# Layer 0 of a two-layer recurrent MoE model: the next tile's projection in six pieces between expert pairs, and a tile's end moved into the next tile

## What was changed

The projection of tile t+1 becomes a transposition ahead of pair 6 and six pieces ahead of pairs 9 to 14. They go through a PSUM bank of their own; the expert slots have three banks (one each for gate, up and router weight) instead of four. Tile t-1's last two down matmuls come ahead of pair 1 of tile t, its sum is copied ahead of slot 6, and its transposition and gate come ahead of pair 3; their buffers are parts of `zs` instead of the activation ring. The transposed router weights of tile t+1 are made at the end of tile t. Several places in the order change: the previous tile's output products on GpSimd from pair 9 to 7 and VectorE's sums of them from step 9 to 10; the preparation products from pair 18 to 21 and their sums from step 18 to 20; the coefficients from step 21 to 24 and the vectors made with them from pair 26 to 28.

```diff
-        yt = act_g[:, 0, :]
-        g_out = act_u[:, 0, :].rearrange("p (s c) -> p s c", s=NS)
+        yt = zs[:, 0, 0:TOK]
+        g_out = zs[:, 1, 0:TOK].rearrange("p (s c) -> p s c", s=NS)
...
-        LN_AT, ROUTE_AT = {(0, 0): 0, (0, 1): 1, (1, 0): 2, (3, 0): 3, (4, 0): 4, (4, 1): 5, (7, 0): 6}, 11
-        POST_AT, SUM_AT, COEF_AT = (9, 12), 18, 21
-        PROJECT_PAIR, NORM_SLOT, INPUT_SLOT = 8, 12, 51
-        POST_SLOT, KEY_SLOT = 39, 66
-        POST_PAIRS, PREP_PAIRS = (9, 17), (18, 26)
+        LN_AT, ROUTE_AT = {(0, 0): 0, (0, 1): 1, (1, 0): 2, (3, 0): 3, (4, 0): 4, (4, 1): 5, (6, 1): 6}, 11
+        POST_AT, SUM_AT, COEF_AT = (10, 13), 20, 24
+        NORM_SLOT, INPUT_SLOT, POST_SLOT, KEY_SLOT = 12, 60, 39, 78
+        POST_PAIRS, PREP_PAIRS = (7, 17), (21, 28)
+
+        SIDE, SUM = 3, 4
+        TAIL_PAIR, Y_SLOT, G_PAIR, XT_PAIR = 1, 6, 3, 6
+        UNITS_AT = (9, 10, 11, 12, 13, 14)
+        UNITS = len(UNITS_AT)
+        WIDE = 512
+        REST = ZW - WIDE
...
+                    if later and s == 1:
+                        store_gate(t - 2)
+                    sp.wait_ge(s_zc, t * UNITS + (s + 3))
                     for b in range(BS):
+                        if later and (s, b) == (0, 1):
+                            sp.wait_ge(s_po, (t - 1) * POST)
...
-                        pool.tensor_tensor(hid[:, p % 2, :], hid1[:, :], c, ALU.mult).then_inc(s_h, 1)
+                        pool.tensor_tensor(hid[:, (p + par) % 2, :], hid1[:, :], c, ALU.mult).then_inc(s_h, 1)
...
+            def project(t, par, k, side):
+
+                bank = pb[:, side, :]
+                if k < 0:
+                    act.wait_ge(s_xt_ps, t + 1)
+                    act.activation(xt_hi[par][:, :], bank, ACT.Copy).then_inc(s_xth, 1)
+                    return
+                act.wait_ge(s_zp, t * UNITS + (k + 1))
+                if k == 0:
+                    act.wait_ge(s_zst, t * (16 * NS * BS))
+                    act.activation(zs[:, 0:3, WIDE:ZW], bank[:, 0:3 * REST].rearrange("p (s c) -> p s c", s=3), ACT.Copy).then_inc(s_zc, 1)
+                elif k == 1:
+                    act.activation(zs[:, 3, WIDE:ZW], bank[:, 0:REST], ACT.Copy).then_inc(s_zc, 1)
+                    act.activation(scores, bank[:, 256:512].rearrange("p (s e) -> p s e", s=NS), ACT.Sigmoid).then_inc(s_sc, 1)
+                else:
+                    act.activation(zs[:, k - 2, 0:WIDE], bank, ACT.Copy).then_inc(s_zc, 1)
+
+            def gate_sums(t):
+
+                act.wait_ge(s_dn, (t + 1) * (PAIRS + 1))
+                act.wait_ge(s_zst, (t + 2) * (16 * NS * BS))
+                act.activation(yt, pb[:, SUM, :], ACT.Copy).then_inc(s_y, 1)
+
+            def gate_out(t):
+                act.wait_ge(s_g_ps, t + 1)
+                act.activation(g_out, pb[:, SIDE, :].rearrange("p (s c) -> p s c", s=NS), ACT.Silu).then_inc(s_g, 1)
+
+            def router_weights(t):
+                act.wait_ge(s_cwt_ps, t + 1)
+                act.activation(cwt[:, :], pb[:, SIDE, :], ACT.Copy).then_inc(s_cwt, 1)
...
+                    if not first and r == Y_SLOT:
+                        gate_sums(t - 1)
+                    if not first and r == 3 * G_PAIR:
+                        gate_out(t - 1)
+                    if ahead and r == 3 * XT_PAIR:
+                        project(t + 1, 1 - par, -1, SIDE)
+                    if ahead and what == 0 and p in UNITS_AT:
+                        if p == UNITS_AT[3]:
+                            act.wait_ge(s_gst, t * 16)
+                        project(t + 1, 1 - par, UNITS_AT.index(p), SIDE)
...
-                    act.activation(dst, pb[0:n, r % 4, :], ACT.Silu if what == 0 else ACT.Copy).then_inc(s_ev, 1)
-                act.wait_ge(s_dn, (t + 1) * (PAIRS + 1))
-                act.activation(yt, pb[:, 4, :], ACT.Copy).then_inc(s_y, 1)
-                act.wait_ge(s_g_ps, t + 1)
-                act.activation(g_out, pb[:, 0, :].rearrange("p (s c) -> p s c", s=NS), ACT.Silu).then_inc(s_g, 1)
+                    act.activation(dst, pb[0:n, what, :], ACT.Silu if what == 0 else ACT.Copy).then_inc(s_ev, 1)
+                if ahead:
+                    router_weights(t + 1)
...
+            def project(t, par, k, side):
+
+                bank = pb[:, side, :]
+                hi, lo = xt_hi[par], xt_lo[par]
+                sub = [slice(P * s, P * (s + 1)) for s in range(NS)]
+                if k < 0:
+                    pe.wait_ge(s_xn, t + 1)
+                    for s in range(NS):
+                        last = pe.transpose(bank[:, sub[s]], xn[:, s, :], ident[:, :])
+                    last.then_inc(s_xt_ps, 1)
+                    return
+                if k == 0:
+                    pe.wait_ge(s_xth, t + 1)
+                    pe.wait_ge(s_xtl, t + 1)
+                    for s in range(3):
+                        last = split3(bank[:, REST * s:REST * (s + 1)], hi[:, sub[s]], lo[:, sub[s]], wp_hi[:, WIDE:ZW], wp_lo[:, WIDE:ZW], first=(s == 0))
+                elif k == 1:
+                    split3(bank[:, 0:REST], hi[:, sub[3]], lo[:, sub[3]], wp_hi[:, WIDE:ZW], wp_lo[:, WIDE:ZW])
+                    for s in range(NS):
+                        last = split3(bank[:, 256 + E0 * s:256 + E0 * (s + 1)], hi[:, sub[s]], lo[:, sub[s]], wr_hi[:, :], wr_lo[:, :], first=False)
+                else:
+                    s = k - 2
+                    last = split3(bank, hi[:, sub[s]], lo[:, sub[s]], wp_hi[:, 0:WIDE], wp_lo[:, 0:WIDE])
+                last.then_inc(s_zp, 1)
...
+            def down(t, par, p):
+                n = P if p < PAIRS else F0
+                pe.wait_ge(s_h, t * (PAIRS + 1) + (p + 1))
+                last = pe.matmul(pb[:, SUM, :], wd[0:n, p, :], hid[0:n, (p + par) % 2, :], start=(p == 0), stop=(p == PAIRS), skip_group_check=True)
+                last.then_inc(s_dn, 1)
+
+            LAG = 2
+
+            def tail(t, par):
+
+                for p in range(PAIRS + 1 - LAG, PAIRS + 1):
+                    down(t, par, p)
+
+            def gate_out(t):
+                pe.wait_ge(s_y, t + 1)
                 for s in range(NS):
-                    if s >= 2:
-                        pe.wait_ge(s_zc, t * NS + (s - 1))
-                    xs = slice(P * s, P * (s + 1))
-                    at = 1024 * (s % 2)
-                    for lo, hi in ((0, 512), (512, ZW)):
-                        last = split3(pbf[:, at + lo:at + hi], xt_hi[par][:, xs], xt_lo[par][:, xs], wp_hi[:, lo:hi], wp_lo[:, lo:hi])
-                    last.then_inc(s_zp, 1)
-                pe.wait_ge(s_zc, t * NS + (NS - 1))
-                for s in range(NS):
-                    xs = slice(P * s, P * (s + 1))
-                    last = split3(pb[:, 0, E0 * s:E0 * (s + 1)], xt_hi[par][:, xs], xt_lo[par][:, xs], wr_hi[:, :], wr_lo[:, :], first=(s == 0))
-                last.then_inc(s_lg, 1)
-
-            def experts(t, par, ahead):
-                pe.wait_ge(s_cws, t + 1)
-                pe.wait_ge(s_ev, t * SLOTS)
-                pe.wait_ge(s_zc, t * NS + NS)
-                pe.wait_ge(s_sc, t + 1)
-                pe.wait_ge(s_g, t)
-                for s in range(NS):
-                    last = pe.transpose(pb[:, 1, P * s:P * (s + 1)], cws[:, s, :].bitcast(F32), ident[:, :])
-                last.then_inc(s_cwt_ps, 1)
-                pe.wait_ge(s_cwt, t + 1)
-                pe.wait_ge(s_sel, 1)
-                pe.wait_ge(s_wd, 32)
-
-                def down(p):
-                    n = P if p < PAIRS else F0
-                    pe.wait_ge(s_h, t * (PAIRS + 1) + (p + 1))
-                    last = pe.matmul(pb[:, 4, :], wd[0:n, p, :], hid[0:n, p % 2, :], start=(p == 0), stop=(p == PAIRS), skip_group_check=True)
-                    last.then_inc(s_dn, 1)
-                    return last
+                    last = pe.transpose(pb[:, SIDE, P * s:P * (s + 1)], yt[:, P * s:P * (s + 1)], ident[:, :])
+                last.then_inc(s_g_ps, 1)
...
+                    if not first and p == TAIL_PAIR:
+                        tail(t - 1, 1 - par)
+                    if not first and p == G_PAIR:
+                        pe.wait_ge(s_cwt, t + 1)
+                        gate_out(t - 1)
+                    if ahead and p == XT_PAIR:
+                        pe.wait_ge(s_g, t)
+                        pe.wait_ge(s_cwt, t + 1)
+                        project(t + 1, 1 - par, -1, SIDE)
+                    if ahead and p in UNITS_AT:
+                        k = UNITS_AT.index(p)
+                        if k > 0:
+                            pe.wait_ge(s_zc, (t + 1) * UNITS + k)
+                        if k == 2:
+                            pe.wait_ge(s_sc, t + 2)
+                        project(t + 1, 1 - par, k, SIDE)
...
```

More of the change, by code:

```diff
@@ L265, in pass_z @@
                 sp.wait_ge(s_zst, (t + 1) * (16 * NS * BS))
-                if later:
-                    sp.wait_ge(s_po, (t - 1) * POST)
```

(112 more changed lines are left out.)

10 lines of the change are left out of this document (removed).

## What the kernel has to compute

```python
# layer 0, recurrent part: 8 heads of 16, scan over the 256 positions
q = silu(x @ Wq); k = silu(x @ Wk); v = silu(x @ Wv)
log_f = log_sigmoid(x @ Wf1 @ Wf2); beta = sigmoid(x @ Wbeta) * 2
# two updates per position of a 16 x 16 state S for each batch and head:
S = exp(g)[..., None] * S + a[..., None] * (b @ S) + k[..., None] * v
o = q @ S
y = o * sigmoid(x @ Wog1 @ Wog2)          # then RMS norm per head, @ Wo

# layer 0, MoE: 64 experts of width 64, top 8 within 4 of 8 groups, and a shared expert
scores = sigmoid(x @ gate_w.T)
y = sum over experts of w[e] * ((silu(x @ Wg[e]) * (x @ Wu[e])) @ Wd[e])
y = y + (silu(x @ Ws_gate) * (x @ Ws_up)) @ Ws_down
```

## The kernel as it stood

| | |
|---|---|
| median of 3 runs | 2328.56 us (2321.31 to 2332.34) |
| profiled execution: time, span | 2325.62 us, 2323.8 us |
| busy share of the span | PE 79%, VectorE (DVE) 66%, ScalarE (ACT) 46%, GpSimd (POOL) 39% |
| an expert pair's two products on GpSimd | 1.281 + 1.286 us |
| from the start of one recurrence step to the next, nothing between | 3.77 us (541.75 to 545.52) |
| first matmul of layer 1's tiles on the chain that ended last | 1279.79 us |

### Profiler output for the unedited kernel

The page is one execution under the profiler, slowest core; times in us unless marked ns, Lnnn a source line. Parts: engine busy times, 40 slices in busy tenths (PEclk is TensorE's granted clock), DMA queues, the critical chain, the costliest instruction groups (busy, mean ns, idle before and its releaser), DMA issues. The chain is left out here.

```text
span 2323.8 us, 35583 instructions
## 1 busy us (share of the span) xinstructions
PE 1826.5 (79%) x10242; PEld 1369.1 (59%) x10242; DVE 1529.5 (66%) x4241; ACT 1074.5 (46%) x1779; POOL 898.4 (39%) x729
## 2 busy tenths in 40 slices
PE   2286786767768578676791798999999899999998
PEld 1154553435435355353450687888888777777777
DVE  3499799798997997979995544444444444444442
ACT  2264564645645456355451354445455344434443
POOL 2768586684876858768782100000000000000000
PEclk8688888888888888888995799999999799999999
DMA  6220110201102002020002300111100000000000
GB/s 112 61 51 0 29 33 6 54 2 29 33 5 46 9 21 41 5 46 5 5 6 53 86 20 17 24 24 19 24 10 27 29 8 14 14 14 14 14 14 12
DMA packets 140830, 60.06 MB, mean 26 GB/s; under 512 B 94599, under 2 KB 135036, under 8 KB 140668
## 3 DMA queue, kind: packets, MB, share of 16 engines
q1 hardware_dynamic: 140668, 58.24, 11.8%
HBM read 37.10 MB, written 21.10 MB: 25 GB/s over the span
## 5 line engine op out<-in xcount | busy, mean ns | idle before, releaser
L559 PE MATMUL pb<-hid,wd 128*128 128x512 f32 x528 | 312.4, 676 | 181.9 <-POOL hid L396 177.5
L392 POOL TENSOR_TENSOR hid<-act_g,act_u 128x512 f32<-128x512 f32 x256 | 328.0, 1281 | 264.5 <-ACT act_c L486 247.0
L396 POOL TENSOR_TENSOR hid<-hid,act_c 128x512 f32<-128x512 f32 x256 | 329.2, 1286 | 20.1
L486 ACT ACTIVATE act_g<-pb 128x512 f32<-128x512 f32 (+1 forms) x264 | 158.6, 601 | 378.2 <-PE pb L509 368.7
L1273 PE MATMUL l_pb<-l_xt,l_big 128*128 128x512 f32 (+1 forms) x1024 | 295.6, 410 | 34.6 <-DVE l_rope L1552 24.5
L1620 DVE SCALAR_TENSOR_TENSOR l_acc<-l_pb,l_gtok,l_acc 128x128 f32<-128x128 f32 x512 | 144.4, 344 | 251.6 <-PE l_pb L1273 251.3
L507 PE MATMUL pb<-xt_hi,wg_hi 128*128 128x512 f32 (+1 forms) x264 | 219.0, 829 | 66.7 <-DMA wd<-in_L_ffn_Ws_down_dram 50.3
L1201 ACT ACTIVATE l_hid<-l_pb,l_cols 128x512 f32<-128x512 f32 x256 | 169.4, 688 | 182.9 <-PE l_pb L1273 182.7
L1273 PEld LDWEIGHTS l_pb<-l_big,l_hid 128*128 128x128 f32 x2048 | 247.1, 192 | 10.5
L559 PEld LDWEIGHTS pb<-hid,wd 128*128 128x128 f32 x528 | 96.7, 206 | 263.2 <-POOL hid L396 243.0
L1662 DVE TENSOR_REDUCE l_mrow<-l_pb 128x2 f32<-128x256 f32 (+1 forms) x256 | 137.1, 555 | 172.4 <-PE l_pb L1273 169.4
(11 more groups left out here) (306 smaller groups left out, 4066.1 us busy)
## 6 DMA issues: line engine op xcount, KB each, us to landing
z_scratch<-zs SPq DMA_DIRECT2D x128, 81.0 KB, 3.7
zr<-z_scratch SPq DMA_DIRECT2D x8, 1296.0 KB, 7.9
x_sb<-in_L_attn_x_dram SPq DMA_DIRECT2D x32, 64.0 KB, 2.0
g_scratch<-act_u SPq DMA_DIRECT2D x8, 256.0 KB, 2.4
y_scratch<-yo SPq DMA_DIRECT2D x8, 256.0 KB, 2.0
l_xs<-in_L_attn_x_dram SPq DMA_DIRECT2D x32, 64.0 KB, 1.9
l_ys<-y_scratch SPq DMA_DIRECT2D x128, 16.0 KB, 1.7
l_gs<-g_scratch SPq DMA_DIRECT2D x8, 256.0 KB, 2.9
```

Of the source, the lines that this page charges most:

```text
L392: pool.tensor_tensor(hid1[:, :], g, u, ALU.mult).then_inc(s_h1, 1)
L396: pool.tensor_tensor(hid[:, p % 2, :], hid1[:, :], c, ALU.mult).then_inc(s_h, 1)
L486: act.activation(dst, pb[0:n, r % 4, :], ACT.Silu if what == 0 else ACT.Copy).then_inc(s_ev, 1)
L559: last = pe.matmul(pb[:, 4, :], wd[0:n, p, :], hid[0:n, p % 2, :], start=(p == 0), stop=(p == PAIRS), skip_group_check=True)
```

## Expected

A ring through VectorE and GpSimd bounds layer 0; changed, it takes 118 us, a second 129 to 132, VectorE 129.9. At 131 us a tile, 11 us less in six or so, 68 us less: 2260 us, range 2238 to 2293.

## On the chip

The kernel now needs 2.5% less time.

The changed kernel takes 2267.51 us, median of 4 runs (2263.57 to 2270.32), against 2329.65 us before: ratio 0.9749, 95% interval 0.9727 to 0.9772. That is 62 us less by the medians and 58 us (53 to 64) by the ratio. The profiled execution took 2270.32 us with a span of 2268.5 us.

The account below looks back on a forecast made before the run.

Parts of the forecast that it names:

- a ring over both engines: Layer 0: claimed to be bound by a ring through VectorE and GpSimd, not by one engine.
- VectorE's wait of 12.3 us a tile goes: VectorE at step 9 waits for the previous tile's output products from GpSimd: 86.1 us in 7 waits, 12.3 us each.
- GpSimd's products ahead of pair 7 instead of 9 shorten the ring by 5.4 us: Output products two pairs earlier on GpSimd, each pair 2.6 to 2.7 us: 43.6 us to the products loses 5.4.
- first ring: Output products to VectorE's coefficients, GpSimd's last expert, tile boundary and next output products: 118 us after the change.
- The six pieces cost 2 to 5 us: The projection's six pieces on TensorE add 2 to 5 us to the ring over the preparation products.
- the second ring: Preparation products to coefficients, last expert, tile boundary and next preparation products: 129 to 132 us, about VectorE's floor.
- A tile takes 142.2 us: Layer 0 tile before the change, computed as (1227.2 - 231.7)/7 = 142.2 us.
- VectorE's own work is 129.9 us a tile: VectorE's own work and smaller waits in a layer 0 tile come to about 129.9 us.
- The gap at the tile's end, 7.5 to 1 us: GpSimd's 7.5 us idle at a tile's end is mostly removed; the new ring counts 1 us there.
- 11 us less in six tiles, little in the first: Layer 0: 131 us a tile, 11 us less in each of six or so, little in the first; 68 us less.
- Three banks and a low clock make a pair 0.8 us longer: Slower case: TensorE restarts at low clock, 26 us over 33 pairs, about 2430 us; slower by over 0.5% 0.04.

## Afterwards

### Why the prediction was right or wrong

The prediction was 2260 us, 2238 to 2293; measured were 2267.5 us. The time was forecast well, in part by luck, and a good part of the reasons was not. A middle tile is counted here from VectorE's first recurrence step of tile 1 to that of tile 7, divided by six.

**Main cause.** In the middle of layer 0 the kernel before is set by the length of a tile on GpSimd. VectorE's wait for the previous tile's output products was only where that showed. Read four steps later, the same products gave no gain at all: 2327.0 us, ratio 1.0007, and VectorE waited up to 10.2 us for the preparation products instead. What made GpSimd's tile long were the 15 us in which the undivided projection left it without experts, its own 5 us of output products behind that gap, and 9.6 us of idle time between tiles. Only 4.0 us of it were a wait for VectorE's coefficients: it was a ring over both engines, as predicted, with its long part on GpSimd. The change takes the projection apart and moves the tail (a tile's last down matmuls, the sum's transposition and its gate) into the next tile. With the output products left where they were it takes 2237.1 us, 88 us less (ratio 0.9625). VectorE then sets the tile with 132.9 us, where it was 148.2 us: it is busy for 98.6% of 233 to 1062 us. With its own placement of these products the change takes 2267.5 us (ratio 0.9749). By the ratios, then, the measured gain of 58 us is one of 87 us from everything else in the change, less 29 us for the new place of 5 us of work.

**"VectorE's wait of 12.3 us a tile goes": right.** No such wait is left in the middle tiles. It had stood with 13.0 to 14.7 us in six tiles, with none in the last and with 3.8 us behind it; 12.3 us was the mean of these seven waits.

**"GpSimd's products ahead of pair 7 instead of 9 shorten the ring by 5.4 us": wrong, and the largest error.** The prediction took this from its first ring, the one over the output products, and gave the move no price in the second, the one over the preparation products, which then set the tile. Taken alone in the kernel before, this move gave 48 us (2276.7 us): the 5 us then lay in the time that the projection takes anyway. In the changed kernel it costs 30 us. There the pieces stand between the pairs in TensorE's program, the second one behind the down matmul of pair 7. The products ahead of pair 7 delay that matmul by 3.42 us of idle TensorE, the piece behind it is copied after a wait of 7.67 us, and GpSimd then runs dry for 4.81 us. Ahead of pair 9 the same products cover the piece's two table loads: ScalarE's waits for that piece fall from 45.6 to 11.2 us in all. With all six pieces in one block ahead of pair 9, where no down matmul stands between them, the place of the products made no such difference (2285.2 us ahead of pair 9, 2279.0 ahead of pair 7). TensorE's program order is what makes this happen; the Trainium skill, Perfetto Trace Analysis, section Tensor Engine Instruction, says that ScalarE, VectorE and GpSimd take their work strictly in order and that TensorE reorders only within limits, weight loads ahead of matmuls. The trace agrees: the second piece's first matmul starts at 548.21 us, behind the waiting down matmul at 547.12 us.

**"The six pieces cost 2 to 5 us": too small for the change as it stands.** From pair 9 to pair 15 GpSimd takes 26.4 us, 10.0 more than six undisturbed pairs of 2.73 us; before, the same six took 18.2 us, 1.8 more. So this stretch is 8.2 us a tile longer. Most of that is not the pieces' own: with the output products left ahead of pair 9, the same stretch takes 20.2 us, 2.0 more than before, as forecast. The rest comes with the products' new place. A smaller part is a wait that the diff shows and the prediction passed over: the gate's store goes out behind the first piece's stores, and ScalarE waits 3.5 us for it in each of six tiles. Issued earlier, it made the stretch 2.1 us shorter and the kernel 9 to 12 us faster (2255.6 us). With 8 us in place of 2 to 5, the second ring comes to 135 us instead of 129 to 132; a tile measured 138.1 us, and VectorE waits 4.2 to 4.6 us in it for just these preparation products. That this ring would be the next limit was right.

**"A tile takes 142.2 us": 6 us too small for a middle tile.** The figure was a mean over all starts of a tile's last expert on GpSimd, and the last of these came only 107.2 us after the one before it (1120.0 to 1227.2). A middle tile took 148.2 us. The last term of either ring was what was left of 142.2 us and so came out too small as well: from a tile's first pair to the output products 43.6 us where 47.5 are measured on the mean, to the preparation products 79.1 us where 82.7 are.

**"VectorE's own work is 129.9 us a tile": 3 us too small.** It was the 142.2 us less the 12.3 us. Where VectorE waits for hardly anything, a middle tile takes 132.9 us.

**"The gap at the tile's end, 7.5 to 1 us": right in direction.** On the mean of six tiles it went from 9.6 to 2.9 us. With the tail put back the kernel is 14 us slower (2281.4 us), and 12 to 16 us slower where the output products stand at their old places (2253.1 against 2237.1 us), 2.5 to 2.7 us a tile: more than half of the gap only moves elsewhere.

**"11 us less in six tiles, little in the first": right as a difference, partly by luck.** It was 10.05 us in each of six, 60.3 us, and 2.4 us in the start and first tile together. But the tile was 148.2 us before, not 142.2, and 138.1 us after, not 131: two errors of 6 and 7 us cancel in the difference. Nor was it foreseen that more was to be had, and that the products' new place would take a third of it away.

**"Three banks and a low clock make a pair 0.8 us longer": not seen as a rule.** Undisturbed pairs take 2.73 us as before, and the mean granted clock in the middle of layer 0 is 0.86 against 0.85. The low clock does show where TensorE had to wait: 0.59 between 547 and 558 us, behind the down matmul of pair 7.

What stays open: how much of the 88 us belongs to the earlier transposition, the bank of its own and the later preparation, which were not tried alone. Spreading the projection (46 to 48 us) and the tail (12 to 16 us) were each undone with the old places of the products, the first in a kernel that has the early store as well; together they leave some 25 us that no run assigns, if the two simply add up.

### What to carry to other kernels

When an engine waits in order for another's product, first move the reading alone in thought: if the producer's own cycle is the long one, the wait turns up again further on, as it did here with 10.2 us. Count a cycle over several engines with the idle time inside it as something that depends on order: 5 us of work cost next to nothing inside the time of a running block and 30 us ahead of a matmul that a later piece stands behind. After a large piece of work has been spread, the places of everything that was fitted around the old gap have to be chosen anew.

### What the runs showed of the hardware

The same matmuls of 512 columns started 0.23 us apart in the kernel with the output products at their old places, between 524 and 540 us, where the granted clock was 1.00, the level of 2.4 GHz, and 0.43 us apart behind TensorE's idle 3.42 us in the changed kernel, between 549 and 555 us, where it was 0.50, the level of 1.2 GHz.

Layer 1, the same program in every kernel here, took between 1071.6 and 1081.2 us from the end of layer 0's last VectorE operation in the profiled executions. Heads of its tiles on the chain that ended last, first before, then after (start, us, what):

```profile
1371.73 2.57 PE l_pb L1273 x14
```

```profile
1310.04 4.15 PE l_pb L1345 x14
```

Fourteen matmuls took 2.57 us in one and 4.15 us in the other. What else makes up the 9.6 us between the extremes stays open. So a few microseconds of difference between two profiled executions need not come from what was changed.

A switch of ScalarE's table cost 1.32 us: in the changed kernel the load at 552.57 us began 0.02 us behind the copy before it, took 1.28 us, and the sigmoid began 0.02 us behind it. The Trainium skill, ScalarE: Activation LUTs, section What ACT_TABLE_LOAD costs, gives about 1283 ns for the load, with which this agrees, and about 1380 ns more for a drain at every switch, 2.66 us in all; in this trace no such time stands beside the load, and the measurement decides.
